# Tiles of 125 edges and blocks of 125 nodes in place of 128 in a two-layer graph network

**Profiler page.** The page is one execution under the profiler, slowest core; times in us unless marked ns, Lnnn a source line. Parts: engine busy times, 40 slices in busy tenths (PEclk is TensorE's granted clock), DMA queues, the critical chain, the costliest instruction groups (busy, mean ns, idle before and its releaser), DMA issues.

```text
span 4209.8 us, 57352 instructions
## 1 busy us (share of the span) xinstructions
PE 1981.1 (47%) x17300; PEld 1732.0 (41%) x17301; DVE 1389.8 (33%) x3316; ACT 962.4 (23%) x2064; POOL 3030.3 (72%) x3202
## 2 busy tenths in 40 slices
PE   4834343434343433433345555555555545555554
PEld 1323333333333333333334444454455445444554
DVE  6722222222222222222223343333333334333333
ACT  4800000000000000000013343343333334343343
POOL 3077777777777777777767777777777777777775
PEclk8955555556555655566556666777766677776766
DMA  7811111111111111111122222222222222222221
GB/s 234 333 39 30 30 31 29 31 31 29 31 30 30 31 30 30 31 30 31 31 48 57 58 57 56 60 56 57 60 56 57 56 60 58 57 60 57 60 56 35
DMA packets 214425, 236.29 MB, mean 56 GB/s; under 512 B 126100, under 2 KB 126100, under 8 KB 214260
## 3 DMA queue, kind: packets, MB, share of 16 engines
q0 software_dynamic: 100032, 102.63, 12.8%
q1 hardware_dynamic: 114356, 133.19, 10.5%
HBM read 172.98 MB, written 62.61 MB: 56 GB/s over the span
## 4 chain that ended last, share of the span: by engine, by line
POOL 62%; issue 26%; PE 7%; DVE 2%; DMA 1%; SPq 1%; ACT 1%; POOLq 1%; DVEq 1%; ACTq 0%
POOL gat L504 62%; PE bank L981 3%; PE bank L964 2%; DVE onehot L316 1%; SPq L355 1%; DMA gat<-y_tab,idx 1%; DVEq L756 0%; PE bank L997 0%; DVE onehot L726 0%; DMA y_tab<-onehot 0%; POOLq L54 0%; POOLq L501 0%; DVE idx L752 0%; DVE acc L759 0%; DVE x1u L720 0%
## 5 line engine op out<-in xcount | busy, mean ns | idle before, releaser
L504 POOL DMA_INDIRECT gat<-y_tab,idx x1563 | 1475.7, 944 | 605.1 <-issue 472.3
L504 POOL DMA_INDIRECT gat<-p_tab,idx x1563 | 1515.5, 970 | 493.0 <-issue 476.1
L981 PE MATMUL bank<-onehot,gat 128*65 128x128 f32 x3126 | 703.9, 418 | 1090.3 <-issue 776.5
L981 PEld LDWEIGHTS bank<-onehot,gat 128*65 128x65 f32 x3126 | 637.1, 228 | 1166.1 <-issue 1166.0
L316 DVE TENSOR_TENSOR onehot<-bank,dloc 128x1024 f32<-128x1024 f32 (+1 forms) x392 | 477.1, 1218 | 10.7 <-issue 7.0
L577 ACT ACTIVATE xs<-acc 65x256 f32 (+1 forms) x98 | 40.1, 409 | 1810.5 <-DVE acc L759 1810.5
L752 DVE COPY idx<-rel_i 128x8 int32 (+1 forms) x200 | 34.6, 174 | 1191.2 <-PE bank L981 1187.5
L915 DVE TENSOR_TENSOR r<-bank,gat 128x512 f32<-128x512 f32 x196 | 135.2, 690 | 868.2 <-DMA gat<-p_tab,idx 819.3
L1050 PE MATMUL bank<-w_ea,ea 128*128 128x128 f32 x1564 | 338.3, 388 | 3.4 <-DMA qwin<-q_tab 3.3
L1050 PEld LDWEIGHTS bank<-w_ea,ea 128*128 128x128 f32 x1564 | 312.7, 296 | 5.7 <-issue 3.5
L635 ACT ACTIVATE h<-r 128x512 bf16<-128x512 f32 x196 | 123.1, 628 | 822.8 <-DVE r L915 822.2
(11 more groups left out here) (114 smaller groups left out, 2118.1 us busy)
## 6 DMA issues: line engine op xcount, KB each, us to landing
y_tab<-onehot SPq DMA_DIRECT2D x98, 512.0 KB, 2.7
ea<-edge_t SPq DMA_DIRECT2D x196, 256.0 KB, 2.7
gat<-y_tab,idx POOLq DMA_INDIRECT x1563, 2.4
gat<-p_tab,idx POOLq DMA_INDIRECT x1563, 2.5
qwin<-q_tab SPq DMA_DIRECT2D x196, 48.0 KB, 2.4
acc<-x_t SPq DMA_DIRECT2D x2, 2869.0 KB, 26.6
q_tab<-q_st SPq DMA_DIRECT2D x49, 96.0 KB, 1.8
p_tab<-p_st SPq DMA_DIRECT2D x49, 64.0 KB
```

Of the source, the lines that this page charges most:

```text
L504: pool.indirect_dma_start(gat[:, t.slot, j, 0:D], None, table, bass.IndirectOffsetOnAxis(ap=idx[:, t.slot, j:j + 1], axis=0)).then_inc(gat ...
L981: mm = pe.matmul(ps[0:width, 0:W], rows[:, j, :], hot[:, j * W:(j + 1) * W], start=(j == 0), stop=(j == n - 1))
```

**Timings so far.**

| what | value |
|---|---|
| median of 3 runs | 4213.44 us (4205.41 to 4214.23) |
| span of the profiled execution | 4209.8 us |
| PE busy | 1981.1 us (47%) |
| PE weight load busy | 1732.0 us (41%) |
| DVE busy | 1389.8 us (33%) |
| ACT busy | 962.4 us (23%) |
| POOL busy | 3030.3 us (72%) |
| share of the chain of waits | POOL 62%, issue 26%, PE 7% |
| 0 to 300 us | POOL 102 us busy, DMA engines 61% busy, 210 GB/s |
| 300 to 2100 us | POOL 1361 us busy, DMA engines 16% busy, 30 GB/s |
| 2100 to 4209 us | POOL 1567 us busy, DMA engines 24% busy, 56 GB/s |

**Task.**

```python
# layer 0: relational convolution
h_src = x[src]
msg = sum(h_src * (etypes == r)[:, None] @ weight[r] for r in range(16))
x = layernorm(x + segment_sum(msg, dst))
# layer 1: message passing
msg_in = concat([edge_attr, x[src], x[dst]])
m = silu(msg_in @ W1_msg + b1_msg) @ W2_msg + b2_msg
node_messages = segment_sum(m, dst) / (1e-6 + degree)
hu = silu(concat([x, node_messages]) @ W1_upd + b1_upd)
x = layernorm(x + hu @ W2_upd + b2_upd)
```

**Change tried.** Tiles of edges and blocks of nodes have 125 members. 200,000 = 200 x 8 x 125 and 12,500 = 100 x 125, so there are 200 groups of eight full tiles, no padded edges, and 100 blocks (50 chunks of 250 nodes) without padded nodes. Every gather, every store of y_tab, p_tab, q_tab and of the output has 125 partitions. The window of nodes that a group sums into, and a tile's place in the one-hot matrices, stay 128 wide (W); what holds transposed edges, weights or windows keeps 128 partitions (Q). The copy of the transposed one-hot matrix leaves out three columns of each tile. The rest of the diff cuts PSUM operands to 125 partitions in the same way.

```diff
-P = 128
+P = 125
+Q = 128
 T = 8
 GE = P * T
 W = 128
@@ buffers
-        acc = sb("acc", [P, NP])
-        x1u = sb("x1u", [P, NB, 2 * D])
+        acc = sb("acc", [Q, NP])
+        x1u_all = sb("x1u", [Q, NB, 2 * D])
+        x1u = x1u_all[0:P, :, :]
...
-        onehot = sb("onehot", [P, U, GE])
-        oh_t = sb("oh_t", [P, 2, GE], BF16)
-
-        ea = sb("ea", [P, U, GE // 2])
-        qwin = sb("qwin", [P, U, 3 * D], BF16)
-        r = sb("r", [P, U, T * D])
+        onehot = sb("onehot", [P, U, T * W])
+        oh_t = sb("oh_t", [Q, 2, T, W], BF16)
+
+        ea = sb("ea", [Q, U, 512])
+        qwin = sb("qwin", [Q, U, 3 * D], BF16)
+        r_all = sb("r", [Q, U, T * D])
+        r = r_all[0:P, :, :]
@@ SP, second edge pass
-                sp.dma_start(ea[:, slot, :], edge_t[:, bass.ds(n * (GE // 2), GE // 2)])\
+                sp.dma_start(ea[:, slot, 0:GE // 2], edge_t[:, bass.ds(n * (GE // 2), GE // 2)])\
@@ ACT
-                    act.activation(y_stage[:, t.slot, 0:HALF], bank[2 * (t.slot % 2)][:, 0:HALF],
+                    act.activation(y_stage[:, t.slot, 0:HALF], bank[2 * (t.slot % 2)][0:P, 0:HALF],
...
-                        n = tiles(t) * P
-                        act.activation(oh_t[:, t.slot % 2, 0:n], bank_t[t.slot % 2][:, 0:n], ACT.Copy)\
+                        n = tiles(t)
+                        by_tile = bank_t[t.slot % 2][:, 0:n * W].rearrange("w (t e) -> w t e", t=n)
+                        act.activation(oh_t[:, t.slot % 2, 0:n, 0:P], by_tile[:, :, 0:P], ACT.Copy)\
@@ DVE
-            dve.memset(acc[:, N:NP], 0)
...
-                    dve.tensor_copy(y_stage[:, t.slot, HALF:RD], bank[2 * (t.slot % 2) + 1][:, 0:HALF])\
+                    dve.tensor_copy(y_stage[:, t.slot, HALF:RD], bank[2 * (t.slot % 2) + 1][0:P, 0:HALF])\
@@ PE
-                        o = bank[2 * (t.slot % 2) + half][:, 0:HALF]
+                        o = bank[2 * (t.slot % 2) + half][0:P, 0:HALF]
...
-                            mm = pe.transpose(bank_t[t.slot % 2][:, j * P:(j + 1) * P],
-                                              hot[:, j * W:(j + 1) * W], ident_bf[:, :])
+                            mm = pe.transpose(bank_t[t.slot % 2][:, j * W:j * W + P],
+                                              hot[:, j * W:(j + 1) * W], ident_bf[0:P, 0:P])
...
-                                mm = pe.matmul(o, oh_t[:, t.slot % 2, j * P:(j + 1) * P],
+                                mm = pe.matmul(o, oh_t[:, t.slot % 2, j, 0:P],
```

More of the change, by code:

```diff
@@ L132, in gnn_kernel @@
         gat = sb("gat", [P, U, T, D1])
-        onehot = sb("onehot", [P, U, GE])
-        oh_t = sb("oh_t", [P, 2, GE], BF16)
-        ea = sb("ea", [P, U, GE // 2])
-        qwin = sb("qwin", [P, U, 3 * D], BF16)
-        r = sb("r", [P, U, T * D])
+        onehot = sb("onehot", [P, U, T * W])
[4 more added lines that the diff above has]
+        r = r_all[0:P, :, :]
         h3 = sb("h3", [P, U, 3, T * D], BF16)
-        seg_s = sb("seg_s", [P, P])
+        seg_s = sb("seg_s", [Q, Q])
         xs = sb("xs", [D1, 2 * P])
@@ L151, in gnn_kernel @@
         eps = sb("eps", [P, 1])
-        zero = sb("zero", [P, 1])
+        zero = sb("zero", [Q, 1])
         deg = sb("deg", [P, 2])
@@ L158, in gnn_kernel @@
         fin = sb("fin", [P, 2, D])
-        ident = sb("ident", [P, P])
-        ident_bf = sb("ident_bf", [P, P], BF16)
-        iota_s = sb("iota_s", [P, W])
+        ident = sb("ident", [Q, Q])
+        ident_bf = sb("ident_bf", [Q, Q], BF16)
+        iota_s = sb("iota_s", [Q, W])
         center = sb("center", [D, D])
-        w_parts = sb("w_parts", [P, 3, RD], BF16)
-        w_ea = sb("w_ea", [P, 2 * D])
+        w_parts = sb("w_parts", [Q, 3, RD], BF16)
+        w_ea = sb("w_ea", [Q, 2 * D])
         w_raw = sb("w_raw", [D, 4 * D])
@@ L177, in gnn_kernel @@
         y_stage = onehot
-        x_rest = r[:, 0:2, :]
-        x_parts = x1u[:, :, :].rearrange("p b f -> p (b f)").bitcast(BF16)
+        x_rest = r_all[:, 0:2, :]
+        x_parts = x1u_all[:, :, :].rearrange("p b f -> p (b f)").bitcast(BF16)
         x_hm, x_lh = x_parts[:, 0:NP], x_parts[:, NP:2 * NP]
@@ L186, in gnn_kernel @@
         hot_bf = onehot[:, :, :].rearrange("p u w -> p (u w)").bitcast(BF16)
-        bank = [ctx.enter_context(nc.psum_tensor(f"bank{i}", [P, 512], F32)) for i in range(6)]
-        bank_t = [ctx.enter_context(nc.psum_tensor(f"bank_t{i}", [P, GE], BF16)) for i in range(2)]
+        bank = [ctx.enter_context(nc.psum_tensor(f"bank{i}", [Q, 512], F32)) for i in range(6)]
+        bank_t = [ctx.enter_context(nc.psum_tensor(f"bank_t{i}", [Q, 1024], BF16)) for i in range(2)]
         seg = [bank[0], bank[1]]
@@ L317, in window_onehot @@
                 out_ap.rearrange("p (t w) -> p t w", t=T),
-                iota[:, 0:W].rearrange("p (a w) -> p a w", a=1).to_broadcast([P, T, W]),
+                iota[0:P, 0:W].rearrange("p (a w) -> p a w", a=1).to_broadcast([P, T, W]),
                 d_ap.rearrange("p (t a) -> p t a", a=1).to_broadcast([P, T, W]), ALU.is_equal)
         def hot_slot(t):
-            return hot_bf[:, t.place * GE:(t.place + 1) * GE]
+            return hot_bf[:, t.place * T * W:(t.place + 1) * T * W]
         def gathered_q(j):
@@ L347, in _ @@
             sp.wait_ge(s_zero, 1)
-            for to, of in ((w_ea[0:D, 0:D], w_msg1[0:D, :]), (w_ea[D:P, D:2 * D], w_msg1[0:D, :]),
+            for to, of in ((w_ea[0:D, 0:D], w_msg1[0:D, :]), (w_ea[D:Q, D:2 * D], w_msg1[0:D, :]),
                            (bias_m[:, :], b_msg1.to_broadcast([P, D])),
@@ L433, in _ @@
             pool.affine_select(out=ident[:, :], in_=ident[:, :], compare_op=ALU.not_equal, fill=1.0,
-                               base=0, pattern=[[-1, P]], channel_multiplier=1).then_inc(s_eye, 1)
+                               base=0, pattern=[[-1, Q]], channel_multiplier=1).then_inc(s_eye, 1)
             pool.affine_select(out=center[:, :], in_=center[:, :], compare_op=ALU.not_equal,
@@ L453, in y_step @@
                         pool.wait_ge(y_in[1], 32)
-                    pool.tensor_copy(x_lh[D:P, bass.ds(t.n * 2 * P, 2 * P)],
-                                     acc[D:P, bass.ds(t.n * 2 * P, 2 * P)]).then_inc(y_high2, 1)
+                    pool.tensor_copy(x_lh[D:Q, bass.ds(t.n * 2 * P, 2 * P)],
+                                     acc[D:Q, bass.ds(t.n * 2 * P, 2 * P)]).then_inc(y_high2, 1)
             pipeline(pool, NB, 0, y_step, peeled=3)
@@ L560, in y_step @@
                         .then_inc(y_md, 1)
-                    act.activation(x_hm[D:P, cols], x_rest[D:P, t.slot, 0:2 * P], ACT.Copy)\
+                    act.activation(x_hm[D:Q, cols], x_rest[D:Q, t.slot, 0:2 * P], ACT.Copy)\
                         .then_inc(y_md, 1)
@@ L585, in deviation @@
                         act.wait_ge(ss_sem, t.n * 2 + b)
-                    act.activation(sq[:, :], nodes[:, first + b * stride:first + b * stride + D],
+                    act.activation(sq[:, :], nodes[0:P, first + b * stride:first + b * stride + D],
                                    ACT.Square, accum_out=ss[:, b:b + 1]).then_inc(ss_sem, 1)
@@ L710, in y_step @@
                     dve.wait_ge(y_high2, t.n + 1)
-                    dve.tensor_tensor(x_rest[D:P, t.slot, 0:2 * P], acc[D:P, cols], x_lh[D:P, cols],
+                    dve.tensor_tensor(x_rest[D:Q, t.slot, 0:2 * P], acc[D:Q, cols], x_lh[D:Q, cols],
                                       ALU.subtract).then_inc(y_rest, 1)
@@ L714, in y_step @@
                         dve.wait_ge(s_wmiddle, 1)
-                        dve.tensor_tensor(w_hl[D:P, :], w_rest[D:P, :], w_mm[D:P, :], ALU.subtract)\
+                        dve.tensor_tensor(w_hl[D:Q, :], w_rest[D:Q, :], w_mm[D:Q, :], ALU.subtract)\
                             .then_inc(s_wlow, 1)
@@ L769, in windows @@
                     dve.wait_ge(g_hot, done + 1)
-                    dve.tensor_scalar(cur[:, :], cur[:, :], -float(W), None, ALU.add)\
+                    dve.tensor_scalar(cur[:, :], cur[:, :], -float(P), None, ALU.add)\
                         .then_inc(g_cur, 1)
                     dve.wait_ge(g_seg, done + 1)
-                    win = acc[0:rows, bass.ds(w * W, W)]
-                    dve.tensor_tensor(win, seg[0][0:rows, 0:W], win, ALU.add).then_inc(g_acc, 1)
+                    win = acc[0:rows, bass.ds(w * P, P)]
+                    dve.tensor_tensor(win, seg[0][0:rows, 0:P], win, ALU.add).then_inc(g_acc, 1)
                     dve.wait_ge(g_acc, done + 2)
@@ L801, in middle @@
                     dve.wait_ge(m_pout, t.n * 16)
-                ps = by_block(nodes[:, :])
+                ps = by_block(nodes[0:P, :])
                 scale = over_features(rstd[:, :])
@@ L869, in node_a @@
                 dve.wait_ge(f_mm, t.n + 1)
-                ps = by_block(nodes[:, 0:2 * D1])
+                ps = by_block(nodes[0:P, 0:2 * D1])
                 dve.tensor_scalar(deg[:, :], ps[:, :, D], EPS_MEAN, None, ALU.add).then_inc(f_deg, 1)
@@ L885, in node_c @@
```

(24 more changed lines are left out.)

**Effect.** Change in run time: +28.1%.

| | before | after |
|---|---|---|
| median | 4210.49 us (4205.41 to 4214.23, 4 runs) | 5392.41 us (5388.61 to 5396.84, 4 runs) |
| ratio | | 1.281 (95% interval 1.2792 to 1.2828) |
| span of the profiled execution | 4209.8 us | 5390.6 us |

A forecast was written before the change was run, and what follows sets the result against it. The prediction took GpSimd's gathers to bound both edge passes and the stores of y_tab the stage ahead of them. It summed 4213 + 93 (more gathers) + 243 (stores) + 4 (end) = 4553 us and predicted 4550 us, range 4300 to 4630.

The forecast's parts named there:

- The step that failed: GpSimd in both edge passes: a gather's cost is mostly per instruction, so 125 rows cost about what 128 do.
- The first stage, ahead of the gathers: Stage storing y_tab ahead of the edge passes: 51.2 MB take 410 us, 243 us more; given 0.8.
- One step of it: Stores of y_tab: 125 partitions, dealt out in equal shares, go to five DMA engines, which move 125 GB/s.
- Another step: Stage ahead of the passes: bound by storing y_tab, 82 stores in 140 us, 16 DMA engines 77% busy at 306 GB/s.
- The additional gathers: Both edge passes: 1600 gathers a pass instead of 1563, at 1.249 and 1.274 us each, 93 us more.
- The end: Kernel's end: the last group has eight tiles instead of three, 4 us more.
- well under half busy: PE, DVE and ACT in the edge passes: well under half busy, so their slightly smaller tiles change nothing.
- The chance for a faster kernel: Gathers 0.1 us cheaper on GpSimd (320 us over 3200), stores keep 16 engines: about 3990 us; faster given 0.05.

**Why the prediction was wrong.**

**The main cause, which the prediction did not see: a gather of 125 rows costs GpSimd 265 ns more than one of 128.** The step that failed held a gather's cost on GpSimd to be mostly per instruction, so that 125 rows cost the 944 ns of 128 rows or a little less, and the two edge passes grow only by 74 additional gathers (93 us). The prediction was 4550 us in all, measured were 5392.41, and a gather took 1209 ns at the median and 1205 at the least. 3200 gathers x 0.265 us are 848 us of the 1182 lost. With only the gathers set back to 128 rows (three of them never read) and everything else of the change in place, the kernel took 4547.96 us instead of 5392.41, and a gather 944 ns.

**What its time follows.** Read by the counts and sizes of their packets, the gathers of all eight row counts tried are 16 lists of the same length, and the length is the row count divided by the largest number up to 16 that divides it. 128 rows make 16 lists of 8 (packets of 2048 B); 125 = 5 x 25 make five lists of 25 rows (6400 B each) and eleven of 25 entries without a row (100 B each). With eight row counts side by side in one kernel the gather took 924 ns at 64 rows (lists of 4), 968 at 128 (8), 976 at 126 (9), 988 at 100 (10), 1205 at 125 (25) and 1285 at 124 (31). It follows the list's length, at 13.4 ns an entry from the shortest to the longest, but for some 20 ns among the short ones (120 rows, also lists of 8, took 987). It does not follow the number of rows, and being no multiple of 16 is not punished as such. Two things stay open. Lists of 25 and 31 entries come in two packets and the others in one; the six short lists alone rise by about 11 ns an entry, which would give 1156 ns at 25 entries, so some 50 ns may belong to the second packet, and no run separates the two. And the trace shows how long the gather holds GpSimd, not what GpSimd does in that time: that it is the writing of the lists is inferred.

**The first stage, ahead of the gathers: right in its sum, +243.9 us for +243 forecast, and in part by luck.** One step of it held: the store of a block of 125 partitions is carried by five DMA engines at 25 GB/s each. That 125 partitions are dealt out in equal shares was my assumption, as no row of before has any; the trace after bears it out. From 60 to 200 us the stores moved 130 GB/s with 32.0% of the engines busy (5 of 16 are 31.3%), where blocks of 128 had moved 306 GB/s. From 100 to 200 us five of their packets were in flight at once for 88% of the time and six for 11%; in the kernel before it was 16 or more for 75%. With each store cut into 112 and 13 partitions, and nothing else put back, the same stage moved 281 GB/s, the first gather started at 245.5 us instead of 460.6, and the kernel took 5182.48 us. Another step did not hold: that the stores bound this stage in the kernel before. They kept the engines 77% busy, but the chain of waits there is 66.6% PE's products, and from 60 to 211 us no engine waited for a store; only with blocks of 125 does the landing of the stores make up 95.3% of it. The parts of the sum missed and made up for each other: from first to last store it took 206.7 us more (381.7 for 175.0), forecast 243; the first store went out 25.7 us later (61.9 us instead of 36.2), behind loads of tables with 125 partitions; and from the last store's issue to the first gather it took 11.5 us more. The part that the tables play rests on the traces alone.

Equal shares over at most 16 engines fit both: 32.0% of the engines busy in the stores, five lists with rows in the gathers. I had applied them to the stores only, where a trace showed a bandwidth that would shrink, and not to the gathers, which use little of the bandwidth (14.3% of the engines from 1000 to 1100 us in the kernel before); there it costs 265 ns on GpSimd, the engine that sets the pace (69% of the chain of waits after the change).

**The additional gathers: right.** With gathers of 128 rows and the store cut in two, both at once, the kernel took 4332.8 us; its two passes were 96 us longer than those of the kernel before, forecast 93.

**The end: wrong in sign, and of no weight.** I allowed 4 us for a fuller last group; after the last gather's start it took 31.4 us instead of 34.0. Nor was PE well under half busy in the second pass of the kernel before, as I had it, but 52%; that had no weight either, as PE is 1% of the chain of waits after the change.

**The chance for a faster kernel** rested on an uneven row count making a gather cheaper. The effect exists with the other sign and almost three times the size assumed: +0.265 us, not -0.1.

The sum as measured: 4210 + 244 (first stage) + 848 (longer gathers) + 93 (74 more of them) - 4 (between the passes and at the end) = 5391 us.

**What to carry to other kernels.**

Choose the number of partitions of a DMA, an indirect one too, by its divisors: gathers of 128, 112 or 64 rows had 16 packets with rows here, while one of 125 had five lists with rows and a store of 125 partitions kept 5.1 engines busy. Padding was cheaper than 125 rows, with rows of 256 B: from 112 to 128 rows a gather grew by 13 ns, from 128 to 125 by 265. That cost 848 us in the gathers, beside the 244 us ahead of them. A count needn't be a multiple of 16 (126 rows, 14 lists with rows, took 976 ns), and being even doesn't help (124 rows, four lists with rows, took 1285). Where the work needs a count like 125, pad the transfer and not the tile (gather 128 rows and read 125), or cut the store into a multiple of 16 and a rest (112 and 13 partitions moved 281 GB/s in place of 130), which doubles the issues. And price the change on the engine that issues the DMAs as well as on those that move the bytes.

**What the hardware showed beside that.**

Loading bf16 weights with 125 columns took longer here than with 128. In the kernel before, 60 to 200 us, against the changed kernel with gathers of 128 rows and the store cut in two, in the same stretch and at nearly the same granted clock (0.97 and 0.93), ns min/median/max:

```profile
L964 PEld LDWEIGHTS bank<-w_parts,x1u x497: 94/98/152, 59.9 to 200.0; 128*128 x166
```
```profile
L972 PEld LDWEIGHTS bank<-w_parts,x1u x439: 132/137/231, 68.6 to 200.0; 128*125 x147
```

94 ns became 132 at the least. In the second pass a bf16 load with 125 rows but 128 columns took 94 at the least (95 before), and one with 128 rows but 125 columns 136 (97 with 128 columns), so the time went with the columns. What it cost was not isolated by a run; PE is 1% of the chain of waits after the change.
